# Expert loops of a routed feed-forward layer: four gate banks and buffers instead of two, rows transposed two slots ahead, the down product two slots behind

## The chip, the cores and the metric

The kernel runs on one core of one Trainium2 chip. The metric is the device time of one execution in microseconds (us); the median of several is compared. The engines are named as the profile names them: PE is TensorE (PEld its weight loads), DVE is VectorE, ACT is ScalarE, POOL is GpSimd, SP is SyncE, which here only issues DMAs.

## The reference

Three layers run one after the other on x of 16 sequences x 256 tokens x 128 features, in float32: an expert layer, windowed attention, and the same expert layer again, each added to x.

```python
x = x + 0.5 * ffn(layernorm(x)); x = x + attention(layernorm(x)); x = x + 0.5 * ffn(layernorm(x))
# ffn, E = 8 experts, K = 2 chosen for each token, HID = 256
_, top_k_idx = top_k(logits, K)              # logits: rms-normalised row times router_w
gate0 = einsum('bld,ehd->bleh', x, gating_w[:, 0])
gate1 = einsum('bld,ehd->bleh', x, gating_w[:, 1])
act = gelu(gate0) * gate1
out = einsum('bleh,ehd,ble->bld', act, linear_w, combine)   # combine: weights of the 2 chosen experts, else 0
```

## The kernel before

Each expert layer is done by sorting. GpSimd scatters every normalised row twice, once for each chosen expert, to a table `xs_rows` in HBM that has a region for each expert. The regions are cut into blocks of 128 rows, which the code calls slots; SLOTS is 72, enough for any routing, so both expert loops run 72 slots, whatever the data are. One slot belongs to one expert. The expert loop, `ffn(ph)`, is written once for each engine, and the engines meet by semaphores alone. What a slot s takes:

1. SP, line 294: one DMA loads the slot's 128 rows from `xs_rows` into entry s mod 8 of the ring XS (XRING = 8). From the second turn of the ring on, SP first waits for `ys_out[r]` (line 292), that is, until the scatter of slot s - 8, which read the row numbers that lie in the same entry (and the result in entry r of YO), has landed. SP issues each load as soon as this is so.
2. PE, line 501, `transpose_in`: turns the rows into PSUM (XTP). ACT, line 780, copies them to SBUF (XST).
3. DVE, line 1029, `gate_columns`: copies the expert's 512 gate columns to WG, three slots ahead.
4. PE, line 512, `gates`: four 128x128x128 products in float32 into the bank HPS; the trace has two records for each, eight in a slot.
5. ACT, line 785: GELU of the first half, into GA. DVE, line 1020, `gate`: times the second half, into AV.
6. PE, line 526, `down`: two products with AV as the weights, four records in a slot, into YPS.
7. DVE, line 1036, `result`: copies YPS to YO. POOL, line 389: an indirect DMA scatters the 128 result rows to `ys_rows`, by the row numbers in the last column of the XS entry.

Each engine works through its instructions in the order written. Before the change PE's step for slot s is: transposition of slot s + 1, gates of slot s, down product of slot s - 1, and then the load of slot s's weight offset from SBUF into a register (line 504, `load_offset`), which the down product of that slot uses. DVE's step is gate product of slot s + 1, result of slot s, gate columns of slot s + 3. ACT's is rows of slot s + 1, GELU of slot s. XST, GA, AV, WG, HPS, XTP and YPS have two buffers each. In the text T(s), G(s), D(s) are the transposition, gates and down product of slot s on PE, and YO(s) is its result copy on DVE. Slots are counted from 0 in each loop; the n-th record of a line gives its slot.

The first expert loop runs from about 128 us of the profiled execution to 265 us, attention up to about 610 us, and the second expert loop from 636 us to 772 us. What lies outside the loops is not touched.

Of the kernel before, what the change touches and what calls it, by code (L numbers as in the profile page):

```python
# [20 lines left out]
ALU = mybir.AluOpType  # L21
ACT = mybir.ActivationFunctionType
AX_X = mybir.AxisListType.X

P = 128
# [15 lines left out]
E, HID, TOPK = 8, 256, 2  # L41
GW = 2 * HID
EW = GW + 2 * D
REGION = NSEQ * L + P
RING = 4
XRING = 2 * RING

SLOTS = -(-((NSEQ * L * TOPK + E * (P - 1)) // P) // XRING) * XRING
SPARE = SLOTS - NSEQ * L * TOPK // P + 1
# [9 lines left out]
def need(eng, sem, value):  # L59

    if not (isinstance(value, int) and value <= 0):
        eng.wait_ge(sem, value)
# [31 lines left out]
def macaron(nc, x, wq, bq, wk, bk, wv, bv, wo, bo, rscale, rw, experts, pes, consts, picks, out):  # L94
# [8 lines left out]
    with ExitStack() as ctx:  # L103
        def sb(name, shape, dt=F32):
            return ctx.enter_context(nc.sbuf_tensor(name, shape, dt))
# [6 lines left out]
        EXP = sb("EXP", [P, E * EW])  # L112
# [7 lines left out]
        o = 0  # L120
# [49 lines left out]
        ROWI, WOFI, TAILI = sb("ROWI", [P, SLOTS], I32), sb("WOFI", [P, SLOTS], I32), sb("TAILI", [P, E], I32)  # L170

        XS = sb("XS", [P, XRING, D + 1])
        XST = [sb(f"XST{i}", [P, P]) for i in range(2)]
        GA = [sb(f"GA{i}", [P, HID]) for i in range(2)]
        AV = [sb(f"AV{i}", [P, HID]) for i in range(2)]
        WG = [sb(f"WG{i}", [P, GW]) for i in range(2)]
# [288 lines left out]
        def _(pe):  # L465
            offsets = [pe.alloc_register(f"weight_offset{r}") for r in range(RING)]

# [25 lines left out]
            def ffn(ph):  # L493
                b = SLOTS * ph
                pe.wait_ge(table_ready, ph + 1)

                def transpose_in(s, r, rounds):

                    pe.wait_ge(xs_in[r], 16 * (rounds + 1 + SLOTS // XRING * ph))

                    pe.transpose(XTP[r % 2], XS[:, r, 0:D], IDN).then_inc(xt_done, 1)  # L501

                def load_offset(s, r):
                    pe.load(offsets[r % RING], WOFI[0:1, bass.ds(s, 1)])

                def gates(s, r):


                    pe.wait_ge(xst_ready, b + s + 1)
                    pe.wait_ge(wg_ready, b + s + 1)  # L510
                    for c in range(GW // P):
                        ins = pe.matmul(HPS[r % 2][:, c * P:(c + 1) * P], WG[r % 2][:, c * P:(c + 1) * P],  # L512
                                        XST[r % 2][:, :], start=True, stop=True)
                    ins.then_inc(h_done, 1)

                def down(s, r):


                    pe.wait_ge(av_ready, b + s + 1)
                    if isinstance(s, int) and s == SLOTS - 1:  # L520
                        pe.wait_ge(yo_ready, b + s - 1)

                    o = nc.s_assert_within(pe.snap(offsets[r % RING]), min_val=0, max_val=(E - 1) * EW,
                                           skip_runtime_bounds_check_because=BOUNDED)
                    for c in range(2):
                        ins = pe.matmul(YPS[r % 2], AV[r % 2][:, c * P:(c + 1) * P],  # L526
                                        EXP[:, bass.ds(o + (GW + c * D), D)], start=(c == 0), stop=(c == 1))
                    ins.then_inc(y_done, 1)

                def step(i, r):  # L530

                    s = i * XRING + r
                    last = isinstance(s, int) and s == SLOTS - 1
# [6 lines left out]
                    if last:  # L540
                        down(s, r)

                transpose_in(0, 0, 0)
                for r in range(XRING):
                    step(0, r)
                with pe.Fori(1, SLOTS // XRING - 1) as i:
                    for r in range(XRING):
                        step(i, r)
                for r in range(XRING):
                    step(SLOTS // XRING - 1, r)  # L550


            def strip(a):
                return slice(a * ROWS32, (a + 1) * ROWS32)
# [211 lines left out]
        def _(act):  # L766
# [7 lines left out]
            def ffn(ph):  # L774
                b = SLOTS * ph

                def rows(s, r):
                    act.wait_ge(xt_done, b + s + 1)
                    need(act, h_done, b + s - 1)
                    act.copy(XST[r % 2][:, :], XTP[r % 2]).then_inc(xst_ready, 1)  # L780

                def gelu(s, r):
                    act.wait_ge(h_done, b + s + 1)
                    need(act, av_ready, b + s - 1)
                    act.activation(GA[r % 2][:, :], HPS[r % 2][:, 0:HID], ACT.Gelu_apprx_tanh).then_inc(gelu_done, 1)  # L785
# [8 lines left out]
                rows(0, 0)  # L794
# [91 lines left out]
        def _(dve):  # L886
# [126 lines left out]
            def ffn(ph):  # L1013
                b = SLOTS * ph

                def gate(s, r):
                    dve.wait_ge(gelu_done, b + s + 1)

                    need(dve, y_done, b + s - 1)
                    dve.tensor_tensor(AV[r % 2][:, :], HPS[r % 2][:, HID:GW], GA[r % 2][:, :], ALU.mult)\  # L1020
                        .then_inc(av_ready, 1)

                def gate_columns(s, r):


                    dve.load(offsets[r % RING], WOFI[0:1, bass.ds(s, 1)])
                    o = nc.s_assert_within(dve.snap(offsets[r % RING]), min_val=0, max_val=(E - 1) * EW,
                                           skip_runtime_bounds_check_because=BOUNDED)
                    dve.tensor_copy(WG[r % 2][:, :], EXP[:, bass.ds(o, GW)]).then_inc(wg_ready, 1)  # L1029

                def result(s, r, i):

                    dve.wait_ge(y_done, b + s + 1)

                    need(dve, ys_out[r], 16 * (i + SLOTS // XRING * ph))
                    dve.tensor_copy(YO[:, r, :], YPS[r % 2]).then_inc(yo_ready, 1)  # L1036

                def ffn_round(i):

                    for r in range(XRING):  # L1040
                        s = i * XRING + r
# [10 lines left out]
                gate_columns(0, 0)  # L1052
                gate_columns(1, 1)
                gate(0, 0)
                gate_columns(2, 2)
                ffn_round(0)
                with dve.Fori(1, SLOTS // XRING - 1) as i:
                    ffn_round(i)
                ffn_round(SLOTS // XRING - 1)

            def combine(g):

# [179 lines left out]
```

## Time and profile before

| | us |
|---|---|
| median of 3 runs | 794.05 (787.74 to 794.35) |
| the profiled execution | 800.25 |
| its span, first to last instruction | 797.8 |
| first expert loop, T(0) to the end of the last down product | 128.5 to 262.5 |
| second expert loop, likewise | 636.6 to 770.2 |

The profile is one execution that took 6 us more than the median. A row of the groups of instructions or of the timeline names line, engine, operation and tiles written and read; the bracket at the end is the engine's idle time before it and what ended it. The ends of PE's matmuls are modelled, so starts are the better mark.

### The profile page before, as it was taken

How to read it: one execution, taken by the hardware profiler on the slowest of the kernel's cores; microseconds unless marked ns; L12 is line 12 of the kernel's file. 1: busy time of each engine (PE TensorE's matmuls, PEld its weight loads, DVE VectorE, ACT ScalarE, POOL GpSimd, SP SyncE). 2: the span in 40 equal slices, each digit the busy share in tenths (PEclk: the TensorE clock that was granted, in tenths of full speed). 3: DMA queues.
4: the chain of work that ended last, by engine and by line, in shares of the span. 5: the costliest groups of instructions: out<-in, count | busy, mean ns of one | idle time of the engine just before them, and what ended most of it. 6: DMA issues, size and time to landing. Idle time of an engine off the chain costs nothing.

```text
span 797.8 us, 22475 instructions
## 1 busy us (share of the span) xinstructions
PE 545.3 (68%) x8018; PEld 481.7 (60%) x8019; DVE 442.4 (55%) x1524; ACT 237.5 (30%) x576; POOL 378.1 (47%) x439
## 2 busy tenths in 40 slices
PE   1605015888989178987888787879784189997950
PEld 1504014888878066876767676767663088887840
DVE  6716162555555535777666666655424446655547
ACT  1101101333333123553434343433222023333313
POOL 8765566555545231334444444452504735554540
PEclk9999999999999559999989899998956599999985
DMA  9311122222222211111121211111100222222229
GB/s 292 108 50 37 44 64 57 68 76 73 75 67 67 66 44 45 36 46 52 33 58 36 58 33 35 33 32 29 45 5 18 74 60 75 78 73 66 73 84 275
DMA packets 62859, 52.64 MB, mean 66 GB/s; under 512 B 9153, under 2 KB 56001, under 8 KB 62657
## 3 DMA queue, kind: packets, MB, share of 16 engines
q1 hardware_dynamic: 54080, 33.68, 16.1%
q0 software_dynamic: 8704, 17.91, 6.7%
q8 instruction: 54, 0.88, 0.5%
q14 instruction: 21, 0.16, 0.1%
HBM read 24.67 MB, written 21.64 MB: 58 GB/s over the span
## 4 chain that ended last, share of the span: by engine, by line
PE 54%; DVE 21%; issue 9%; another core or an unknown queue 5%; POOL 4%; DMA 3%; SPq 2%; ACT 2%; DVEq 0%; POOLq 0%; ACTq 0%
PE PS L512 16%; PE PS L526 9%; PE PS L580 4%; PE PS L713 4%; PE PS L574 3%; DVE X L1074 3%; PE PS L570 3%; PE PS L716 3%; POOL xs_rows L373 3%; DVE MB L1102 3%; PE PS L501 3%; PE PS L665 2%; DVE BT L956 2%; PE PS L659 1%
## 5 line engine op out<-in xcount | busy, mean ns | idle before, releaser
L389 POOL DMA_INDIRECT ys_rows<-YO,XS x144 | 139.4, 968 | 130.0 <-DVE YO L1036 67.9
L512 PE MATMUL PS<-XST,WG 128*128 128x128 f32 x1152 | 161.2, 284 | 7.1 <-DVE WG L1029 5.6
L373 POOL DMA_INDIRECT xs_rows<-XN,IDX x128 | 126.7, 990 | 55.7 <-issue 34.9
L512 PEld LDWEIGHTS PS<-XST,WG 128*128 128x128 f32 x1152 | 142.3, 194 | 14.8 <-ACT XST L780 8.1
L1020 DVE TENSOR_TENSOR AV<-PS,GA 128x256 f32<-128x256 f32 x144 | 61.0, 423 | 114.0 <-ACT GA L785 88.0
L1102 DVE TENSOR_REDUCE MB<-PS 128x8 f32<-128x1024 f32 x64 | 77.9, 1217 | 50.9 <-PE PS L570 42.0
L526 PE MATMUL PS<-EXP,AV 128*128 x576 | 90.1, 279 | 18.6 <-DVE AV L1020 18.6
L574 PE MATMUL PS<-QM,K 32*128 32x128 f32 x1024 | 85.3, 311 | 13.1 <-DVE MB L1102 13.0
L785 ACT ACTIVATE GA<-PS 128x256 f32<-128x256 f32 x144 | 55.4, 385 | 119.8 <-PE PS L512 85.6
L526 PEld LDWEIGHTS PS<-EXP,AV 128*128 128x128 f32 x576 | 75.9, 192 | 22.0 <-issue 21.7
L574 PEld LDWEIGHTS PS<-QM,K 32*128 32x128 f32 x1024 | 72.3, 212 | 20.3 <-issue 20.3
L580 PE MATMUL PS<-MT,PICKS 32*128 32x128 f32 x1024 | 80.5, 312 | 1.7 <-issue 1.4
L580 PEld LDWEIGHTS PS<-MT,PICKS 32*128 32x128 f32 x1024 | 73.1, 220 | 9.2 <-issue 8.1
L412 POOL TENSOR_TENSOR QM<-QS,CN 128x256 f32<-128x256 f32 x64 | 37.2, 611 | 76.4 <-ACT QS L824 76.4
L501 PE MATMUL PS<-CN,XS 128*128 128x128 f32 x144 | 43.4, 301 | 42.4 <-DMA XS<-xs_rows 40.2
L1029 DVE COPY WG<-EXP 128x512 f32 x144 | 63.5, 442 | 14.7 <-issue 12.2
L780 ACT COPY XST<-PS 128x128 f32<-128x128 f32 x144 | 38.2, 266 | 112.1 <-PE PS L501 106.1
L809 ACT ACTIVATE PT<-PS 128x1024 f32<-128x1024 f32 x64 | 62.7, 1019 | 22.8 <-PE PS L574 11.5
L570 PE MATMUL PS<-K,QM 32*128 32x128 f32 x768 | 64.2, 298 | 1.1 <-issue 1.1
L570 PEld LDWEIGHTS PS<-K,QM 32*128 32x128 f32 x768 | 56.0, 209 | 2.2 <-issue 1.6
L1112 DVE RECIPROCAL RDEN<-PS 128x128 f32<-128x128 f32 x32 | 30.6, 955 | 46.5 <-PE PS L716 44.6
L713 PE MATMUL PS<-PT,VM 128*32 128x64 f32 (+1 forms) x1536 | 45.5, 250 | 13.3 <-issue 10.8
(140 smaller groups left out, 800.6 us busy)
## 6 DMA issues: line engine op xcount, KB each, us to landing
XS<-xs_rows SPq DMA_DIRECT2D x144, 64.5 KB
VM<-VM SPq DMA_DIRECT2D x32, 160.0 KB, 2.6
YG<-ys_rows SPq DMA_DIRECT2D x16, 256.0 KB, 3.3
XN<-ys_rows SPq DMA_DIRECT2D x16, 256.0 KB, 5.0
EXP<-experts SPq DMA_DIRECT2D x1, 3072.0 KB, 11.8
ys_rows<-YO,XS POOLq DMA_INDIRECT x144
X<-x SPq DMA_DIRECT2D x4, 512.0 KB, 6.2
xs_rows<-XN,IDX POOLq DMA_INDIRECT x128
```

The costliest lines, as they stand in the source:

```text
L373: pool.indirect_dma_start(xs, bass.IndirectOffsetOnAxis(ap=IDX[:, place, c, i:i + 1], axis=0), XN[:, c, place, i, :], None).then_inc(scatt ...
L389: pool.indirect_dma_start(ys, bass.IndirectOffsetOnAxis(ap=XS[:, r, D:D + 1].bitcast(U32), axis=0), YO[:, r, :], None).then_inc(ys_out[r], 16)
L501: pe.transpose(XTP[r % 2], XS[:, r, 0:D], IDN).then_inc(xt_done, 1)
L512: ins = pe.matmul(HPS[r % 2][:, c * P:(c + 1) * P], WG[r % 2][:, c * P:(c + 1) * P], XST[r % 2][:, :], start=True, stop=True)
L526: ins = pe.matmul(YPS[r % 2], AV[r % 2][:, c * P:(c + 1) * P], EXP[:, bass.ds(o + (GW + c * D), D)], start=(c == 0), stop=(c == 1))
L570: return pe.matmul(ABANK[a % 2][:, v * P:(v + 1) * P], queries(t, a, v), window(t, a, v), start=True, stop=True)
L574: return pe.matmul(BBANK[a][:, v * P:(v + 1) * P], window(t, a, v), queries(t, a, v), start=(v == 0), stop=False, skip_group_check=True)
L580: return pe.matmul(BBANK[a][:, v * P:(v + 1) * P], SEL[strip(a), pick, :], MT[strip(a), :], start=False, stop=True, skip_group_check=True)
L713: pe.matmul(out, columns(w, b, h), weighted_by(h, b, r), start=(h == 0), stop=(h == HQ - 1))
L809: return act.activation(PT[t % 2][:, 2 * half:2 * half + 2, :], PS[:, 2 + 2 * half:4 + 2 * half, :], ACT.Exp)
L1029: dve.tensor_copy(WG[r % 2][:, :], EXP[:, bass.ds(o, GW)]).then_inc(wg_ready, 1)
L1102: return dve.tensor_reduce(out, PS[:, 0:2, :].rearrange("p a (v k) -> p a v k", k=P), AX_X, ALU.max, negate=True)
```

## The change

LAG = 2 is new. HPS, XST, GA, AV and WG get four buffers (RING = 4); HPS takes PSUM banks 0 to 3, XTP banks 4 and 5. PE's step for slot s becomes: transposition of slot s + 2, load of slot s's weight offset, gates of slot s, down product of slot s - 2. DVE's step becomes gate product of slot s, result of slot s - 2, gate columns of slot s + 3; ACT's becomes rows of slot s + 2, GELU of slot s. Waits for a free buffer look back four slots instead of two, and three waits are added that the order no longer implies: XTP free before a transposition, YPS free before a down product, WG free before the column copy. The rings XS and YO keep eight entries, and the code of SP and POOL is the same.

```diff
+LAG = 2
-        XST = [sb(f"XST{i}", [P, P]) for i in range(2)]
+        XST = [sb(f"XST{i}", [P, P]) for i in range(RING)]
...
-        HPS = [PS[:, i, :] for i in range(2)]
-        XTP = [PS[:, 2 + i, 0:P] for i in range(2)]
+        HPS = [PS[:, i, :] for i in range(RING)]
+        XTP = [PS[:, RING + i, 0:P] for i in range(2)]
...
                 def transpose_in(s, r, rounds):
                     pe.wait_ge(xs_in[r], 16 * (rounds + 1 + SLOTS // XRING * ph))
-
+                    need(pe, xst_ready, b + s - 1)
                     pe.transpose(XTP[r % 2], XS[:, r, 0:D], IDN).then_inc(xt_done, 1)
...
                     pe.wait_ge(av_ready, b + s + 1)
-                    if isinstance(s, int) and s == SLOTS - 1:
-                        pe.wait_ge(yo_ready, b + s - 1)
+                    need(pe, yo_ready, b + s - 1)
...
-                    if not last:
-                        transpose_in(s + 1, (r + 1) % XRING, i + (r + 1) // XRING)
+                    if not (fixed and s + LAG >= SLOTS):
+                        transpose_in(s + LAG, (r + LAG) % XRING, i + (r + LAG) // XRING)
+                    load_offset(s, r)
                     gates(s, r)
-                    if not (isinstance(s, int) and s == 0):
-                        down(s - 1, (r - 1) % XRING)
-                    load_offset(s, r)
+                    if not (fixed and s < LAG):
+                        down(s - LAG, (r - LAG) % XRING)
...
                 def step(s, r):
-                    if not (isinstance(s, int) and s == SLOTS - 1):
-                        rows(s + 1, r + 1)
+                    if not (isinstance(s, int) and s + LAG >= SLOTS):
+                        rows(s + LAG, r + LAG)
                     gelu(s, r)
...
-                        if not (fixed and s + 1 >= SLOTS):
-                            gate(s + 1, r + 1)
-                        result(s, r, i)
+                        gate(s, r)
+                        if not (fixed and s < LAG):
+                            result(s - LAG, (r - LAG) % XRING, i if r >= LAG else i - 1)
                         if not (fixed and s + 3 >= SLOTS):
                             gate_columns(s + 3, r + 3)
```

PE's order at the first step of its loop body (r = 0; ISA and REGISTER_ALU rows compute addresses or values to wait for; the number at a tile is the buffer), before:

```order
L501 MATMUL PS<-CN,XS 128x128 [waits xs_in1]
L509 ISA
L512 MATMUL PS<-XST0,WG0 128x128 [waits wg_ready,xst_ready]
L512 MATMUL PS<-XST0,WG0 128x128 x3
L523 ISA [waits av_ready]
L526 MATMUL PS<-EXP,AV1 128x128
L526 ISA
L526 MATMUL PS<-EXP,AV1 128x128
L504 ISA
L504 TENSOR_LOAD WOFI
```

and in the changed kernel:

```order
L63 ISA [waits xs_in2]
L502 MATMUL PS<-CN,XS 128x128 [waits xst_ready]
L505 ISA
L505 TENSOR_LOAD WOFI
L513 MATMUL PS<-XST0,WG0 128x128 [waits wg_ready,xst_ready]
L513 MATMUL PS<-XST0,WG0 128x128 x3
L520 REGISTER_ALU
L63 REGISTER_ALU [waits av_ready]
L523 ISA [waits yo_ready]
L526 MATMUL PS<-EXP,AV2 128x128
L526 ISA
L526 MATMUL PS<-EXP,AV2 128x128
```

The transposition is of ring entry 2 instead of 1, the down product of the slot two back (AV2 of four, where AV1 of two was the slot before), and the register load has moved from behind the down product to between transposition and gates.

DVE's order around two result copies early in the first loop (the ring entry of YO is the number in ys_out), before:

```order
L1020 TENSOR_TENSOR AV0<-PS,GA0 128x256 [waits y_done,gelu_done]
L1036 COPY YO<-PS 128x128 [waits ys_out1,y_done]
L1026 ISA
L1026 TENSOR_LOAD WOFI
L1027 ISA
L1029 COPY WG0<-EXP 128x512
```

and in the changed kernel:

```order
L1021 TENSOR_TENSOR AV3<-PS,GA3 128x256 [waits y_done,gelu_done]
L1037 COPY YO<-PS 128x128 [waits ys_out1,y_done]
L1027 TENSOR_LOAD WOFI [waits h_done]
L1028 ISA
L1030 COPY WG2<-EXP 128x512
```

The result copy of slot 1 stood behind the gate product of slot 2 and now stands behind that of slot 3.

## Rows read from the trace of the kernel before

**Rows 1.** The page of the kernel before: whole program, then 40 slices of its span.

```profile
PE 545.3 (68%) x8018; PEld 481.7 (60%) x8019; DVE 442.4 (55%) x1524; ACT 237.5 (30%) x576; POOL 378.1 (47%) x439
...
PE   1605015888989178987888787879784189997950
```

**Rows 2.** Busy time in both expert loops and in a stretch behind the first.

```profile
core 0: us, PE busy (x) PEld busy (x) DVE busy (x) ACT busy (x) POOL busy (x), PEclk, DMA share, GB/s
128.50:262.50 134.00, 118.59 (x936) 110.25 (x936) 74.84 (x214) 45.76 (x146) 69.14 (x71) 1.00 0.25 69
636.60:770.20 133.60, 120.18 (x936) 110.99 (x936) 75.34 (x215) 44.39 (x144) 69.37 (x72) 0.98 0.25 70
265.00:270.00 5.00, 0.00 (x0) 0.00 (x0) 0.35 (x2) 0.00 (x0) 0.47 (x1) 0.50 0.39 117
```

**Rows 3.** Waits in the first expert loop (its start included).

```profile
PE PS L501 <- DMA XS<-xs_rows: 22.5, 2, 22.2
...
PE PS L526 <- DVE AV L1020: 8.6, 8, 1.7
...
PEld PS L512 <- ACT XST L780: 6.0, 7, 1.1
...
PE PS L512 <- DVE WG L1029: 3.9, 6, 0.9
```

**Rows 4.** Timeline, 190.7 to 196.6 us: slots 33 to 36 of the first loop.

```profile
start us, us, engine line op out<-in xcount [idle before <-releaser]
...
190.72 0.33 PE L501 MATMUL PS<-CN,XS 128*128 128x128 f32 x1
...
190.94 1.13 PE L512 MATMUL PS<-XST,WG 128*128 128x128 f32 x8
...
192.35 0.27 PE L501 MATMUL PS<-CN,XS 128*128 128x128 f32 x1
...
192.46 1.11 PE L512 MATMUL PS<-XST,WG 128*128 128x128 f32 x8
192.52 0.42 DVE L1020 TENSOR_TENSOR AV<-PS,GA 128x256 f32<-128x256 f32 x1 [0.31 <-PE PS L526]
...
192.87 0.28 DVE L1036 COPY YO<-PS 128x128 f32<-128x128 f32 x1
...
193.85 0.27 PE L501 MATMUL PS<-CN,XS 128*128 128x128 f32 x1
...
193.94 0.96 POOL L389 DMA_INDIRECT ys_rows<-YO,XS  x1 [0.53 <-issue]
193.96 1.11 PE L512 MATMUL PS<-XST,WG 128*128 128x128 f32 x8
195.39 0.39 ACT L785 ACTIVATE GA<-PS 128x256 f32<-128x256 f32 x1 [2.46 <-PE PS L512]
...
195.81 0.42 DVE L1020 TENSOR_TENSOR AV<-PS,GA 128x256 f32<-128x256 f32 x1 [2.17 <-ACT GA L785]
...
196.15 0.28 DVE L1036 COPY YO<-PS 128x128 f32<-128x128 f32 x1
...
196.39 0.48 PE L526 MATMUL PS<-EXP,AV 128*128 x2 [1.32 <-DVE AV L1020]
```

**Rows 5.** Timeline of SyncE, 196.5 to 197.2 us: the load into the ring entry of slot 33.

```profile
196.70 0.33 SPq L294 DMA_DIRECT2D XS<-xs_rows  x1
```

**Rows 6.** Timeline of SyncE, 126.6 to 128 us: the first two loads.

```profile
126.77 1.06 SPq L294 DMA_DIRECT2D XS<-xs_rows  x2
```

**Rows 7.** Timeline, 128.4 to 133.6 us: the first three slots.

```profile
128.54 0.45 PE L501 MATMUL PS<-CN,XS 128*128 128x128 f32 x1 [22.22 <-DMA XS<-xs_rows]
...
133.27 0.54 PE L512 MATMUL PS<-XST,WG 128*128 128x128 f32 x3
```

**Rows 8.** The register load of the weight offset, first loop.

```profile
L504 PEldq TENSOR_LOAD <-WOFI x72: 297/302/493, 129.4 to 260.9; - x72
L504 PEldq FUSED_REGOPS  x56: 37/37/42, 145.8 to 245.9; - x56
```

More of the change, by code:

```diff
@@ L172, in macaron @@
         XS = sb("XS", [P, XRING, D + 1])
-        XST = [sb(f"XST{i}", [P, P]) for i in range(2)]
-        GA = [sb(f"GA{i}", [P, HID]) for i in range(2)]
-        AV = [sb(f"AV{i}", [P, HID]) for i in range(2)]
-        WG = [sb(f"WG{i}", [P, GW]) for i in range(2)]
+        XST = [sb(f"XST{i}", [P, P]) for i in range(RING)]
+        GA = [sb(f"GA{i}", [P, HID]) for i in range(RING)]
+        AV = [sb(f"AV{i}", [P, HID]) for i in range(RING)]
+        WG = [sb(f"WG{i}", [P, GW]) for i in range(RING)]
         YO = sb("YO", [P, XRING, D])
@@ L511, in gates @@
                     for c in range(GW // P):
-                        ins = pe.matmul(HPS[r % 2][:, c * P:(c + 1) * P], WG[r % 2][:, c * P:(c + 1) * P],
-                                        XST[r % 2][:, :], start=True, stop=True)
+                        ins = pe.matmul(HPS[r % RING][:, c * P:(c + 1) * P], WG[r % RING][:, c * P:(c + 1) * P],
+                                        XST[r % RING][:, :], start=True, stop=True)
                     ins.then_inc(h_done, 1)
@@ L525, in down @@
                     for c in range(2):
-                        ins = pe.matmul(YPS[r % 2], AV[r % 2][:, c * P:(c + 1) * P],
+                        ins = pe.matmul(YPS[r % 2], AV[r % RING][:, c * P:(c + 1) * P],
                                         EXP[:, bass.ds(o + (GW + c * D), D)], start=(c == 0), stop=(c == 1))
@@ L532, in step @@
                     s = i * XRING + r
-                    last = isinstance(s, int) and s == SLOTS - 1
-                    if not last:
-                        transpose_in(s + 1, (r + 1) % XRING, i + (r + 1) // XRING)
+                    fixed = isinstance(s, int)
+                    if not (fixed and s + LAG >= SLOTS):
+                        transpose_in(s + LAG, (r + LAG) % XRING, i + (r + LAG) // XRING)
+                    load_offset(s, r)
                     gates(s, r)
-                    if not (isinstance(s, int) and s == 0):
-                        down(s - 1, (r - 1) % XRING)
-                    load_offset(s, r)
-                    if last:
-                        down(s, r)
-                transpose_in(0, 0, 0)
+                    if not (fixed and s < LAG):
+                        down(s - LAG, (r - LAG) % XRING)
+                for s in range(LAG):
+                    transpose_in(s, s, 0)
                 for r in range(XRING):
@@ L550, in ffn @@
                     step(SLOTS // XRING - 1, r)
+                for s in range(SLOTS - LAG, SLOTS):
+                    down(s, s % XRING)
             def strip(a):
@@ L778, in rows @@
                     act.wait_ge(xt_done, b + s + 1)
-                    need(act, h_done, b + s - 1)
-                    act.copy(XST[r % 2][:, :], XTP[r % 2]).then_inc(xst_ready, 1)
+                    need(act, h_done, b + s - RING + 1)
+                    act.copy(XST[r % RING][:, :], XTP[r % 2]).then_inc(xst_ready, 1)
                 def gelu(s, r):
                     act.wait_ge(h_done, b + s + 1)
-                    need(act, av_ready, b + s - 1)
-                    act.activation(GA[r % 2][:, :], HPS[r % 2][:, 0:HID], ACT.Gelu_apprx_tanh).then_inc(gelu_done, 1)
+                    need(act, av_ready, b + s - RING + 1)
+                    act.activation(GA[r % RING][:, :], HPS[r % RING][:, 0:HID], ACT.Gelu_apprx_tanh).then_inc(gelu_done, 1)
                 def step(s, r):
-                    if not (isinstance(s, int) and s == SLOTS - 1):
-                        rows(s + 1, r + 1)
+                    if not (isinstance(s, int) and s + LAG >= SLOTS):
+                        rows(s + LAG, r + LAG)
                     gelu(s, r)
                 act.activation(TINY[:, :], BQ[:, :], ACT.Gelu_apprx_tanh).then_inc(act_step, 1)
-                rows(0, 0)
+                for s in range(LAG):
+                    rows(s, s)
                 for s in range(RING):
@@ L1017, in gate @@
                     dve.wait_ge(gelu_done, b + s + 1)
-                    need(dve, y_done, b + s - 1)
-                    dve.tensor_tensor(AV[r % 2][:, :], HPS[r % 2][:, HID:GW], GA[r % 2][:, :], ALU.mult)\
+                    need(dve, y_done, b + s - RING + 1)
+                    dve.tensor_tensor(AV[r % RING][:, :], HPS[r % RING][:, HID:GW], GA[r % RING][:, :], ALU.mult)\
                         .then_inc(av_ready, 1)
                 def gate_columns(s, r):
+                    need(dve, h_done, b + s - RING + 1)
                     dve.load(offsets[r % RING], WOFI[0:1, bass.ds(s, 1)])
@@ L1028, in gate_columns @@
                                            skip_runtime_bounds_check_because=BOUNDED)
-                    dve.tensor_copy(WG[r % 2][:, :], EXP[:, bass.ds(o, GW)]).then_inc(wg_ready, 1)
+                    dve.tensor_copy(WG[r % RING][:, :], EXP[:, bass.ds(o, GW)]).then_inc(wg_ready, 1)
                 def result(s, r, i):
@@ L1051, in ffn @@
                 dve.wait_ge(e_loaded, 16)
[L1052 to L1055, printed above, removed]
+                for s in range(3):
+                    gate_columns(s, s)
                 ffn_round(0)
-                with dve.Fori(1, SLOTS // XRING - 1) as i:
+                ffn_round(1)
+                with dve.Fori(2, SLOTS // XRING - 1) as i:
                     ffn_round(i)
                 ffn_round(SLOTS // XRING - 1)
+                for s in range(SLOTS - LAG, SLOTS):
+                    result(s, s % XRING, SLOTS // XRING - 1)
             def combine(g):
```

## Prediction

> **What bounds the kernel now.** I read the page first: PE is the busiest engine, 68% of the span, and the slices show it at 8 and 9 tenths in the two expert loops, slices 7 to 13 and 33 to 39 [rows 1]. The change touches nothing else, so I went on to the busy time of those two stretches. The loops take 134.0 and 133.6 us, and PE is busy for 118.6 and 120.2 us of them at the full clock; DVE, the next, for 75 us [rows 2]. Then the timeline of a few slots. Between two transpositions there are 192.35 to 193.85, that is 1.50 us, where nothing is late [rows 4]: this is what a slot's 13 matmul records cost PE. 72 slots of it are 108 us, so a loop loses 26 us, 0.36 us a slot. The waits say to whom: PE waits 8.6 us for DVE's gate product before a down product, and its gates wait some 10 us for copied rows or gate columns; for rows from HBM it waits at the very start alone, 2 times, 22.2 us of the 22.5 before the first slot [rows 3]. One such loss is in the timeline: the gates of slot 36 start at 193.96, those of slot 35 had started 1.5 us before, but ACT's GELU of slot 35 begins at 195.39 after 2.46 us of idleness, the gate product follows at 195.81, and PE stands for 1.32 us before the down product [rows 4]. The change is aimed at this: with a slot more between gates and down product such a delay of 1.3 us would be covered by the next 1.5 us of PE work.
>
> So PE with late hand-overs bounds the loop, and the loads are hidden. The question is by how much.
>
> **The ring of eight.** A load into an XS entry waits until the scatter of the slot that had it eight before has landed. This makes a loop of work through five engines, and the changed order puts more PE work into it. Its links, from rows:
>
> a. Gates to result. G(34) starts at 190.94, YO(33) at 192.87 [rows 4]: 1.93 us. Between them lie the gates, GELU, the gate product and, side by side with these, the down product that DVE copies; the copy stands behind the gate product in DVE's queue, so the gate product sets it.
> b. Result to scatter: 192.87 to 193.94 [rows 4], 1.07 us.
> c. Scatter to next load of the entry: 193.94 to 196.70 [rows 4, 5], 2.76 us, in which the scatter lands in HBM and SP, woken by it, reads the row number and issues.
> d. Load to transposition. The first load is issued at 126.77 [rows 6] and T(0), which waited for it, starts at 128.54 [rows 7]: 1.8 us.
> e. Transposition to the gates behind it in the same step: 190.72 to 190.94 [rows 4], 0.22 us.
>
> Before, YO(s) follows G(s + 1), which stands behind T(s + 2). A turn of the ring is thus T(s + 2), e, a, b, c, d, T(s + 8): 0.22 + 1.93 + 1.07 + 2.76 + 1.8 = 7.8 us for six slots, 1.30 us a slot, below the 1.50 us that PE needs. The ring hides.
>
> After, YO(s) follows G(s + 2), which stands behind T(s + 4). The same chain then has to fit between T(s + 4) and T(s + 8): four slots. The register load of the weight offset is in it as well now, because it stands between the transposition and the gates: 0.30 us, with 0.04 us for its address [rows 8]. So a turn is 7.8 + 0.34 = 8.1 us for four slots, **2.03 us a slot**, against 134.0/72 = 1.86 us now. The ring becomes the bound, and everything that the larger lag was to hide is hidden behind a longer wait for DMAs.
>
> **The rest of the change, part by part.** Four buffers of HPS, XST, GA, AV and WG: no instruction is added, and the waits for a free one look back to work that is long done. The three added waits: XTP free (the copy of slot s - 2 came a step and more earlier), YPS free (YO(s - 2) precedes the gate product of slot s + 1 in DVE's queue, and PE reaches D(s) behind G(s + 2)), WG free (the gates of the slot four back). Each costs an instruction of PE's or DVE's sequencer, some 0.04 us like the address row of [rows 8]; on DVE there is room for it, on PE it is in the wait for the rows; if that cover goes they are 0.1 us a slot. Queued behind the transposition that now waits for rows are PE's gates and the down product; behind those, the whole chain, which is what makes the turn. Where PE is not waiting, inside a group of four, the register load may cost up to its 0.30 us a slot, since only the transposition is queued ahead of it instead of the down product's four records; nothing shows which part. Bounds 0 and 0.30; I take 0.05, since most of a group's time is spent behind queued gates.
>
> On the register load the Trainium skill speaks the other way. By "TensorE: Matmul & The Clock Gate", table at its head, TensorE has a queue of 64 instructions, so that its sequencer could run ahead and the load would cost nothing; a turn would then be 7.8 us and a slot 1.95, 10 us less in the sum. The rows before show the load beside running down products and can't decide it, and a sequencer that waits for rows has nothing ahead of it to hide the load behind.
>
> **The late hand-overs stay.** A delay like that at 195.39 lies on link a: YO(34) at 196.15 is 3.69 us after G(35) at 192.46 [rows 4], instead of 1.93. In a chain without slack it counts in full when it hits the chain that leads. PE loses 0.36 us a slot to them now. A turn holds four slots, and each of the four interleaved chains meets only part of them, but PE's order carries the delay of one over to the next. Bounds for a turn: 0 and 4 x 0.36 = 1.4 us; I take one slot's share, 0.4 us. Turn: 8.1 + 0.4 = 8.5 us.
>
> **The sum of a loop.** The first eight loads need no scatter. G(2) starts at 133.27, 4.7 us after T(0) [rows 7], and stays there; YO(0) now follows it, so T(8) is at 4.7 + 1.93 + 1.07 + 2.76 + 1.8 = 12.3 us. T(8) to T(68) are 15 turns, 15 x 8.5 = 127.5 us. T(69) to T(71) follow PE's pace, 3 x 1.55 = 4.6 us. Behind T(71) come the register load and gates of 69, 70 and 71 (0.6 + 2 x 1.5), the gate product of the last (1.93) and its down product (some 0.9, the 0.7 us of the row at 196.39 and its wait [rows 4] taken together): 6.4 us. Total 12.3 + 127.5 + 4.6 + 6.4 = 150.8 us against 134.0 and 133.6. Both loops: 2 x 17 = **34 us more**. The profiled execution would be 800.25 + 34 = 834; on the median, which is 6 us below it, **828 us**.
>
> Range of this case: with turns of 7.8 us (register load hidden as now, no delays) a loop is 12.3 + 117 + 4.6 + 6.1 = 140 us, +13 in both loops, 807. With turns of 8.1 + 1.0 us it is 159.8, +52, 846; with 1.4 us of delays, 165.8 and 858.
>
> **Rivals.**
> - The lag pays and the ring doesn't bind: faster. The mechanism is the cover for late hand-overs between G(s) and D(s). It decides if the chain from T(s + 4) to T(s + 8) takes under 4 x 1.5 = 6.0 us. Then a slot is 1.5 to 1.55 us, a loop 72 x 1.53 = 110 us, and the time 794 - 2 x 24 = 746. For it: all of PE's waits inside the loop are of this kind [rows 3]. Against it: links b, c and d alone are 5.6 us, and each is a row of a transfer or of the engine that issues it, not a wait for something that the change moves.
> - Both in balance, no change: a turn of 7.4 us. It needs 0.4 us less than the smallest sum of the links. 790 to 801.
> - The clock falls. With 2 us of waiting for rows in every turn PE may be granted half. Behind the first loop, where PE did nothing, it had 0.50 of its clock [rows 2], its level of 1.2 GHz; with gaps of up to 1.3 us in the loop it kept 1.00 there. At half clock the gates and the transposition ahead of them, about 1.1 us of the chain, double: turns of 9.6 us, a loop of some 167 us, 861 us. The Trainium skill says in "TensorE: Matmul & The Clock Gate", "HAM oscillation", that waits for DMAs between short bursts of products can make the clock fall each time; no row of this kernel shows so for gaps of 2 us.
>
> **How the numbers follow.** Ring-bound at full clock 0.77, clock falls 0.09 (both slower), faster 0.08, balance 0.06. A run of this kernel can tell a change from about 1%, 8 us. The low end of the range is that of the forecast's case, 806; the high end takes delays between its 1.0 and 1.4 us a turn, 854. Outside remain the fast case, half of the balance, and the clock. Slower by over 1%: 0.86; within: 0.06; faster: 0.08.
>
> **What the profile after would show.** The transposition becomes the row before which PE is idle, released by the DMA XS<-xs_rows, with 20 to 30 us in each loop where it had nothing but the start. T's come in groups of four, 1.5 us apart, then a gap of about 2 us, 8.1 us and more from group to group. Result to scatter stays 1.07 and scatter to load 2.8. The waits of PE for the gate product and for XST and WG are gone. I am wrong if PE waits for rows nowhere past the start (then the ring has slack that I have not seen), or if the transposition's wait is there but the loop is not longer; and wrong in size if the gates start 0.2 us behind a late transposition rather than 0.56.

## The result, and the profile after

The changed kernel takes 843.38 us (median of 10 runs, 837.55 to 849.53) against 794.24 us (10 runs, 787.74 to 806.20): a ratio of 1.064, 95% interval 1.059 to 1.069. It is slower by 49 us, as forecast in direction and by the forecast's mechanism; 828 us had been forecast, with 806 to 854 as the range. The ratios here and below leave out executions more than 1.5% above the fastest of the same kernel, the medians keep them.

The page of the changed kernel: busy times, two rows of its 40 slices, and the group of the transpositions (now line 502), whose last part is the idle time before them. To be set against [rows 1, 3]:

```profile
PE 552.9 (66%) x8018; PEld 479.2 (57%) x8019; DVE 443.7 (53%) x1524; ACT 241.7 (29%) x576; POOL 376.0 (45%) x439
...
PE   2513107788888448987978787879741787877750
...
PEclk9999999999999858999989999989875799999985
...
L502 PE MATMUL PS<-CN,XS 128*128 128x128 f32 x144 | 44.7, 311 | 81.5 <-DMA XS<-xs_rows 79.8
```

PE did the same work in a longer span, and stood 81.5 us before transpositions, 79.8 of them until rows had come from HBM. Some 40 us of that are the two starts, where it waits as before; the other 40 are new, some 20 in each loop.

Busy time in both expert loops, columns as in [rows 2]:

```profile
126.90:285.20 158.30, 128.24 (x936) 113.25 (x936) 74.53 (x213) 47.97 (x146) 68.02 (x71) 0.98 0.21 59
650.80:809.30 158.50, 127.01 (x936) 112.70 (x936) 75.44 (x213) 46.48 (x144) 67.88 (x71) 0.97 0.21 58
```

158.3 and 158.5 us, against 134.0 and 133.6: both loops together are 49 us longer, as much as the medians differ. The two profiled executions differ by less, 837.6 against 797.8 us of span: the stretch between the loops, which the change doesn't touch, took 365.6 us in this one and 374.1 us in the one before, at a granted clock of 0.86 against 0.83. In the loops the clock stayed at 0.98 and 0.97 of full.

Who waited, in the first loop without its start (engine, line, what it waited for: us in total, times, longest), against [rows 3]:

```profile
PE PS L502 <- DMA XS<-xs_rows: 19.1, 30, 1.9
...
PE PS L513 <- issue: 7.5, 30, 0.3
...
PE PS L513 <- ACT XST L780: 0.6, 2, 0.3
...
PE PS L513 <- DVE WG L1030: 0.3, 1, 0.3
```

The waits for the gate product before a down product (8.6 us before) have no row any more, and those for copied rows and gate columns are down from 10 us to about one. The change did what it was made for. In their place stands a wait for the DMA that was hidden, before 30 of the first loop's transpositions. The row "issue" is time in which PE's gates waited for nothing that the profile shows, 30 times 0.25 us: it has no row of that size before, and it stands where the register load now is, between a transposition and its gates. With the load moved back (below) the row is gone.

One turn of the ring in the timeline (T(33) is the first row) and the load that SyncE issued in it:

```profile
195.41 0.32 PE L502 MATMUL PS<-CN,XS 128*128 128x128 f32 x1 [0.39 <-DMA XS<-xs_rows]
...
195.99 1.13 PE L513 MATMUL PS<-XST,WG 128*128 128x128 f32 x8 [0.26 <-issue]
...
197.41 0.27 PE L502 MATMUL PS<-CN,XS 128*128 128x128 f32 x1
...
197.57 0.42 DVE L1021 TENSOR_TENSOR AV<-PS,GA 128x256 f32<-128x256 f32 x1 [1.42 <-PE PS L526]
...
197.92 0.28 DVE L1037 COPY YO<-PS 128x128 f32<-128x128 f32 x1
...
198.99 0.96 POOL L390 DMA_INDIRECT ys_rows<-YO,XS  x1 [1.59 <-DVE YO L1037]
198.99 0.27 PE L502 MATMUL PS<-CN,XS 128*128 128x128 f32 x1
...
201.31 0.32 PE L502 MATMUL PS<-CN,XS 128*128 128x128 f32 x1 [0.53 <-DMA XS<-xs_rows]
...
201.89 1.13 PE L513 MATMUL PS<-XST,WG 128*128 128x128 f32 x8 [0.26 <-issue]
...
203.90 0.33 PE L502 MATMUL PS<-CN,XS 128*128 128x128 f32 x1 [0.43 <-DMA XS<-xs_rows]
```

```profile
202.03 0.24 SPq L295 DMA_DIRECT2D XS<-xs_rows  x1
```

T(33) starts at 195.41, G(31) at 195.99 (link e, 0.58), YO(29) at 197.92 (a, 1.93), its scatter at 198.99 (b, 1.07), the load of slot 37 into the same entry at 202.03 (c, 3.04), T(37) at 203.90 (d, 1.87). The five add up to 8.49 us, and 203.90 - 195.41 is 8.49 us: there is no slack in this turn of the chain, and it carries four slots. T(34) and T(35), the two transpositions between that follow at 197.41 and 198.99 without a wait, show that PE could have gone on.

### The profile page after: what moved, and what is told of

Read it like the earlier page. It is cut to its first block, busy times and chain, and to the rows that moved or that the text cites. A ratio compares the mean times of both kernels' runs of the same rounds, so it can differ in the third digit from the quotient of the medians.

```text
span 837.6 us, 22667 instructions
## 1 busy us (share of the span) xinstructions
PE 552.9 (66%) x8018; PEld 479.2 (57%) x8019; DVE 443.7 (53%) x1524; ACT 241.7 (29%) x576; POOL 376.0 (45%) x439
## 4 chain that ended last, share of the span: by engine, by line
PE 36%; DVE 19%; DMA 16%; issue 14%; another core or an unknown queue 5%; POOL 4%; SPq 2%; ACT 2%; DVEq 1%; POOLq 0%; ACTq 0%
PE PS L513 8%; DMA ys_rows<-YO,XS 8%; DMA XS<-xs_rows 6%; PE PS L580 4%; PE PS L713 3%; PE PS L574 3%; DVE X L1076 3%; DVE MB L1104 3%; PE PS L570 3%; POOL xs_rows L374 3%; PE PS L526 2%; PE PS L716 2%; PE PS L665 2%; PE PS L502 2%
## 5 line engine op out<-in xcount | busy, mean ns | idle before, releaser
L513 PE MATMUL PS<-XST,WG 128*128 128x128 f32 x1152 | 166.4, 290 | 18.1 <-issue 13.7
L513 PEld LDWEIGHTS PS<-XST,WG 128*128 128x128 f32 x1152 | 146.7, 199 | 33.5 <-issue 30.7
L502 PE MATMUL PS<-CN,XS 128*128 128x128 f32 x144 | 44.7, 311 | 81.5 <-DMA XS<-xs_rows 79.8
L785 ACT ACTIVATE GA<-PS 128x256 f32<-128x256 f32 x144 | 55.2, 383 | 145.9 <-PE PS L513 127.5
L574 PE MATMUL PS<-QM,K 32*128 32x128 f32 x1024 | 82.8, 301 | 14.3 <-DVE MB L1104 13.8
L574 PEld LDWEIGHTS PS<-QM,K 32*128 32x128 f32 x1024 | 69.2, 202 | 21.8 <-issue 20.1
L580 PE MATMUL PS<-MT,PICKS 32*128 32x128 f32 x1024 | 76.4, 300 | 1.0 <-issue 0.7
L502 PEld LDWEIGHTS PS<-CN,XS 128*128 128x128 f32 x144 | 21.1, 146 | 94.9 <-issue 82.3
L580 PEld LDWEIGHTS PS<-MT,PICKS 32*128 32x128 f32 x1024 | 69.2, 209 | 8.9 <-issue 7.8
```

Source lines behind the costliest of these rows:

```text
L513: ins = pe.matmul(HPS[r % RING][:, c * P:(c + 1) * P], WG[r % RING][:, c * P:(c + 1) * P], XST[r % RING][:, :], start=True, stop=True)
L574: return pe.matmul(BBANK[a][:, v * P:(v + 1) * P], window(t, a, v), queries(t, a, v), start=(v == 0), stop=False, skip_group_check=True)
L580: return pe.matmul(BBANK[a][:, v * P:(v + 1) * P], SEL[strip(a), pick, :], MT[strip(a), :], start=False, stop=True, skip_group_check=True)
```

## The experiments

All are compared with the kernel before, run beside them on the same chip; its median differed from session to session (784.9 to 800.1 us), so ratios are what to read. "A slot" is the mean distance of transpositions from T(8) to T(64), first and second loop, in the one profiled execution of each; a turn's slots are the entries of the ring less the slots of lag on both sides. The brackets are 95% intervals.

| kernel | slots in a turn | a slot, us | ratio to before |
|---|---|---|---|
| before | 8 - 2 = 6 | 1.84, 1.84 | 1 |
| changed | 8 - 4 = 4 | 2.19, 2.20 | 1.064 (1.059 to 1.069) |
| ring12: changed, rings of 12 | 12 - 4 = 8 | 1.85, 1.81 | 1.006 (1.002 to 1.011) |
| before_ring12: before, rings of 12 | 12 - 2 = 10 | 1.83, 1.83 | 0.995 (0.991 to 0.999) |
| load_back: changed, register load back | 4 | 2.05, 2.08 | 1.039 (1.032 to 1.046) |
| lag3: changed, lag of three | 8 - 6 = 2 | 4.63, 4.67 | 1159.23 us, one run |
| t1d2: down lag alone, register load back | 8 - 3 = 5 | 1.95, 1.98 | 1.013 (1.009 to 1.017) |
| t1d2_ring12: the same, rings of 12 | 12 - 3 = 9 | 1.85, 1.90 | 1.011 (1.005 to 1.018) |
| ring24_lag3: lag of three, rings of 24 | 24 - 6 = 18 | 1.81, 1.74 | 1.023 (1.013 to 1.032) |
| ring12_y3: ring12, three YPS buffers | 8 | 1.89, 1.91 | 1.016 (1.008 to 1.023) |
| ring12_one: ring12, gates as one product | 8 | 1.67, 1.72 | 0.983 (0.977 to 0.989) |
| before_one: before, gates as one product | 6 | 1.74, 1.77 | 0.973 (0.966 to 0.980) |
| ring12_half: ring12, half the down product | 8 | 1.86, 1.90 | 1.017 (1.010 to 1.024) |
| before_half: before, half the down product | 6 | 1.93, 1.80 | 1.020 (1.010 to 1.030) |

### Is it the ring?

**Rings of 12** in the changed kernel:

```diff
-XRING = 2 * RING
+XRING = 3 * RING
```

> The changed kernel with rings XS and YO of 12 entries instead of 8. Theory (the ring of eight is the bound): a turn of 8.7 us as the changed kernel has it now spans 12 - 4 = 8 slots, 1.1 us a slot, so PE's pace of 1.5 to 1.65 us a slot returns, a loop takes 110 to 120 us, and with the late hand-overs covered the time is 745 to 770 us, faster than before. Rival (the register load ahead of the gates and the added waits cost the time): it stays within 1% of the changed kernel, 835 to 850 us. A third, that the late hand-overs are not covered by the lag: about 794 us.

The 49 us are gone: 797.45 us, 1.006 of before. The loops take 136.9 and 133.9 us, and PE waits for rows only once after the start, for 0.4 us:

```profile
126.40:263.30 136.90, 119.94 (x936) 111.94 (x936) 70.23 (x214) 42.41 (x146) 70.24 (x71) 0.97 0.23 68
629.70:763.60 133.90, 117.87 (x936) 109.62 (x936) 70.04 (x214) 40.92 (x144) 70.20 (x71) 0.97 0.24 70
```

```profile
PE PS L526 <- DVE YO L1037: 14.2, 13, 2.7
...
PE PS L502 <- DMA XS<-xs_rows: 0.4, 1, 0.4
PE PS L513 <- DVE WG L1030: 0.3, 1, 0.3
```

So the ring is the cause of the loss; the register load and the added waits, which this kernel still has, cost that much only where the ring is the bound. What is left beside before_ring12 (0.995, below) is 1%. But the gain did not come, and the expected 745 to 770 us were missed: the time is that of the expectation's third case, in which the lag doesn't cover the late hand-overs. More on that below.

**Rings of 12 in the kernel before**, same edit.

> The kernel before with rings of 12 entries. Theory: its ring of eight gave six slots for a turn of 7.8 us and hid behind PE, so more entries change nothing: 786 to 802 us, within 1% of before. Rival (the ring costs the kernel before as well, by turns lengthened by late hand-overs): more than 1% faster, down to 780.

794.59 us, ratio 0.995: within 1%, as for a ring that hides. The kernel before loses half a percent to it at the most likely (interval 0.1 to 0.9%).

**A lag of three**, rings of 8:

```diff
-LAG = 2
+LAG = 3
```

> The changed kernel with a lag of three on both sides, rings of 8. Theory: a turn of 8.7 us now spans 8 - 6 = 2 slots, 4.35 us a slot; 31 turns of 8.7 from T(8) to T(70) and some 23 us around them are 293 us a loop, 159 more than before, time about 1110 us (1080 to 1140). Rival (no ring bound; order or waits of PE): a few per cent from the changed kernel, 800 to 880 us.

1159.23 us. Order and waits of PE are nearly those of the changed kernel; only the slots in a turn fell from four to two, and a slot went from 2.2 to 4.65 us. This is the sharpest of the tests, though a single run: the same order with rings of 24 (below) takes 796.70 us. The expected 1110 was 49 us too low (its range ended at 1140), and the windows and one turn of the timeline say why:

```profile
126.60:442.60 316.00, 198.31 (x936) 175.91 (x936) 76.59 (x214) 47.97 (x146) 68.73 (x71) 0.70 0.10 29
810.50:1128.80 318.30, 192.93 (x936) 175.47 (x936) 76.37 (x214) 46.48 (x144) 68.59 (x71) 0.70 0.10 29
```

```profile
PE PS L502 <- DMA XS<-xs_rows: 108.4, 41, 4.7
```

```profile
201.01 0.42 PE L502 MATMUL PS<-CN,XS 128*128 128x128 f32 x1
...
201.22 1.92 PE L513 MATMUL PS<-XST,WG 128*128 128x128 f32 x8
201.25 0.29 DVE L1037 COPY YO<-PS 128x128 f32<-128x128 f32 x1
...
202.33 0.96 POOL L390 DMA_INDIRECT ys_rows<-YO,XS  x1 [5.79 <-DVE YO L1037]
...
206.97 0.47 PE L502 MATMUL PS<-CN,XS 128*128 128x128 f32 x1 [3.37 <-DMA XS<-xs_rows]
```

PE waits for rows up to 4.7 us at a time in this loop, and its granted clock in the loops is 0.70, a mean of stretches at 1.00 and at 0.50: here the four gate products take 1.92 us instead of 1.13. A turn is 9.3 us instead of 8.7; from T(8) to T(70) the 31 turns took 286.1 and 289.3 us instead of the expected 270, which is 35 of the 49 us. Of the links only the one from gates to result grew by more than 0.1 us, from 2.0 to 2.7 on the mean. It is the rival of the falling clock, which the changed kernel with waits of at most 2.1 us did not meet.

**The register load back** behind the down product, rings of 8:

```diff
-                    load_offset(s, r)
                     gates(s, r)
                     if not (fixed and s < LAG):
                         down(s - LAG, (r - LAG) % XRING)
+                    load_offset(s, r)
```

> The changed kernel with the register load of the weight offset back behind the down product, rings of 8. Theory: a turn is 0.3 us shorter, 15 turns in each loop, so 9 to 11 us less than the changed kernel: 832 to 835 us. Rival (the moved load is the main cost): 800 us or less.

826.09 us, ratio 1.039. The loops:

```profile
126.60:275.20 148.60, 118.19 (x936) 110.81 (x936) 76.60 (x214) 48.08 (x146) 67.90 (x70) 0.99 0.22 62
644.00:796.00 152.00, 118.64 (x936) 111.21 (x936) 76.50 (x214) 46.60 (x144) 68.44 (x71) 0.97 0.21 61
```

148.6 and 152.0 us, together 16 less than the changed kernel's, where 9 to 11 were expected; the median of 826.09 us is 17 below the changed kernel's and outside the expected 832 to 835. The load was in the chain, as forecast, and about a third of the loss of 49 us hangs on where it stands. The median distance of gates behind their transposition fell from 0.44 and 0.46 to 0.16 us. Over the turns of slots 8 to 55 the mean turn fell by 0.56 us: 0.26 of it here, and 0.29 between the issue of the load of rows and the transposition (2.33 to 2.04 us). The forecast had counted 0.34.

**The down lag alone**, rows one slot ahead as before (the register load behind the down product; LAG is replaced by AHEAD = 1 and BEHIND = 2 in all places):

```diff
-                    if not (fixed and s + LAG >= SLOTS):
-                        transpose_in(s + LAG, (r + LAG) % XRING, i + (r + LAG) // XRING)
+                    if not (fixed and s + AHEAD >= SLOTS):
+                        transpose_in(s + AHEAD, (r + AHEAD) % XRING, i + (r + AHEAD) // XRING)
```

> The changed kernel with rings of 8, rows transposed one slot ahead as before, the down product two slots behind, and the register load behind the down product. Ring theory: a turn of 7.9 to 8.4 us for 8 - 3 = 5 slots, 1.58 to 1.68 us a slot, under PE's pace of 1.77, so the ring nearly hides: 786 to 806 us. If instead each slot of lag costs about half of what both cost (24 us of 49), it is 810 to 820 us.

Its ratio is 1.013. The median of 811.11 us lies in the range of the other theory, but beside a before of 800.11 us, so the loss is 11 us and not the 25 that half the loss would be. The profiled execution, of 816.27 us, is the longest of the ten. In it five slots at 1.96 us are a turn of 9.8 us, longer than the changed kernel's 8.75, because the link from gates to result takes 3.0 us on the mean instead of 2.0; and PE still waits for rows in the loop:

```profile
PE PS L502 <- DMA XS<-xs_rows: 20.2, 21, 3.1
```

**The same with rings of 12** (XRING = 3 * RING added):

> Rows transposed one slot ahead, down product two behind, register load behind the down product, rings of 12. Ring theory: what the same order lost with rings of 8 (11 us over before) was the ring; a turn of 9.8 us for 12 - 3 = 9 slots is 1.09 us a slot, so 788 to 802 us. If the loss was the down lag itself, it stays at 805 to 815 us.

791.92 us is in the expected range, but the kernel before, run beside it, is 784.93, and the ratio 1.011 is not to be told from the 1.013 with rings of 8. A slot fell from 1.96 to 1.87 us, but the first of these is from that longest execution. What this order loses can't be put down to the ring by these runs.

### Why does the lag not pay without the ring?

Where nothing waits, PE's records put a slot at 1.50 us and less (the shortest distance of two transpositions is 1.45). No kernel with these products came near it on the mean. The rival that had priced the covered hand-overs at 746 us rested on those 1.50 us.

The timeline of the kernel with rings of 12 shows what is late:

```profile
183.41 0.27 PE L502 MATMUL PS<-CN,XS 128*128 128x128 f32 x1
...
183.72 0.27 ACT L780 COPY XST<-PS 128x128 f32<-128x128 f32 x1 [0.30 <-PE PS L502]
...
184.69 0.61 PE L526 MATMUL PS<-EXP,AV 128*128 x4
...
185.13 0.27 PE L502 MATMUL PS<-CN,XS 128*128 128x128 f32 x1
...
185.24 1.06 PE L513 MATMUL PS<-XST,WG 128*128 128x128 f32 x8
...
186.14 0.61 PE L526 MATMUL PS<-EXP,AV 128*128 x4
...
187.00 0.29 DVE L1037 COPY YO<-PS 128x128 f32<-128x128 f32 x1 [1.23 <-PE PS L526]
...
187.72 0.27 ACT L780 COPY XST<-PS 128x128 f32<-128x128 f32 x1 [2.45 <-PE PS L502]
```

T(32) at 183.41 is copied by ACT 0.31 us later. D(28) has its four records from 184.69, T(33) its one at 185.13; PE's later records go on at full pace. Yet DVE, idle, starts to copy D(28)'s result at 187.00, and ACT, idle for 2.45 us for PE alone, copies T(33) at 187.72, 2.6 us after it. By the records, the semaphore updates of PE's products reach both engines late, and then several together. Over all slots, ACT's copy starts 0.38 and 0.41 us after the transposition in the kernel before (medians of both loops), 0.36 and 0.38 in the changed kernel, where PE pauses for rows, and 1.35 and 1.62 with rings of 12. These medians hold copies that stood in ACT's own queue as well. Where ACT was idle before the copy, it started more than 0.8 us after the transposition in 21 of 106 cases before, in none of 140 in the changed kernel, and in 38 of 84 with rings of 12. So late copies are the more frequent in the kernel whose order lets PE's records run on. But they don't go with the pace: before and ring12 both take 1.81 to 1.85 us a slot. Nor can the trace tell a late update from a record that is early, that is, from products done later than their records say; no run separates the two. The late GELU of [rows 4] has the same look: ACT idle for 2.46 us for PE, whose gate records had started by 192.46 and lasted 1.11 us.

Six kernels tried this further.

**Three YPS buffers**, since PE now waited 14 us in the first loop for the result copy of two slots before. HPS has three banks for it, which the order allows:

```diff
-        HPS = [PS[:, i, :] for i in range(RING)]
-        XTP = [PS[:, RING + i, 0:P] for i in range(2)]
-        YPS = [PS[:, 6 + i, 0:D] for i in range(2)]
+        HPS = [PS[:, i, :] for i in range(3)]
+        XTP = [PS[:, 3 + i, 0:P] for i in range(2)]
+        YPS = [PS[:, 5 + i, 0:D] for i in range(3)]
...
-                    need(pe, yo_ready, b + s - 1)
+                    need(pe, yo_ready, b + s - 2)
```

> The changed kernel with rings of 12 and three YPS buffers (three HPS banks instead of four, which needs no wait; ACT's loop body is 12 slots for it), so that a down product waits for the result copy of three slots before instead of two. In the run with rings of 12 alone the ring had gone and the time was that of before, with PE waiting 11 us in the first loop for result copies. Theory Y (the added wait for YPS has taken the ring's place): 745 to 775 us. Theory P (PE's own pace, with semaphore updates that come late when it runs closed up, is 1.77 us a slot, whatever waits are left): 788 to 800 us.

810.30 us, ratio 1.016: no gain. The wait for result copies is gone, and PE stands before the down product for the gate product instead:

```profile
PE PS L526 <- DVE AV L1021: 14.9, 13, 1.8
```

So the added wait had not by itself taken the ring's place. The time is above theory P's range as well; the edit also takes a bank from HPS, and no run shows what that costs.

**A lag of three with rings of 24** (LAG = 3, XRING = 6 * RING, and DVE's loop over the middle rounds, of which none is left, taken out):

> A lag of three on both sides with rings of 24. Ring theory: 24 - 6 = 18 slots for a turn of 10 us, so the 1159 us that this lag took with rings of 8 fall to PE's pace. Theory P: more cover buys nothing, 790 to 812 us. Theory H (hand-overs that two slots of lag don't cover): under 785 us.

796.70 us beside 784.93, ratio 1.023. From 1159 us, with the same order, to this by the length of the ring alone; and three slots of cover buy no more than two or one. 790 to 812 us was theory P's range.

**The gates as one product** of 512 columns with the rows as weights, with rings of 12 and in the kernel before. The gates come out transposed, so these two don't compute the layer:

```diff
-                    for c in range(GW // P):
-                        ins = pe.matmul(HPS[r % RING][:, c * P:(c + 1) * P], WG[r % RING][:, c * P:(c + 1) * P],
-                                        XST[r % RING][:, :], start=True, stop=True)
+                    ins = pe.matmul(HPS[r % RING], XST[r % RING][:, :], WG[r % RING][:, :], start=True, stop=True)
```

> The changed kernel with rings of 12 and the gates as one product of 512 columns, rows as the weights, instead of four of 128 columns: the columns streamed stay the same, PE has two weight loads and matmul records a slot for the gates instead of eight. The gates come out with rows on partitions, so the result is not the layer's; everything behind works on the same shapes. Theory P1 (late updates come with the number of PE instructions): they go, the lag then covers what is left, a slot takes 1.45 to 1.6 us, 735 to 765 us. Theory P2 (they come with the columns streamed, or with the waits between engines): 785 to 800 us.

> The kernel before with the gates as one product of 512 columns, rows as the weights (so the result is not the layer's). Theory P1 (late updates come with the number of PE instructions): a slot falls from 1.85 to about 1.5 us, 744 to 765 us. Theory P2: 785 to 800 us, as before.

784.89 and 777.76 us, ratios 0.983 and 0.973. One long product in place of four short ones with the same columns helps, by 15 and 22 us beside 800.11. Whether it is by the fewer products, by the fewer weight loads or by the changed roles of the operands isn't separated. Neither range was met: the 35 to 60 us of theory P1 did not come, and the "nothing" of P2 is excluded too, by the ratios.

**Half the down product** (the second half of the hidden columns is left out of the result):

```diff
-                    for c in range(2):
+                    for c in range(1):
...
-                                        EXP[:, bass.ds(o + (GW + c * D), D)], start=(c == 0), stop=(c == 1))
+                                        EXP[:, bass.ds(o + (GW + c * D), D)], start=True, stop=True)
```

> The changed kernel with rings of 12 and only the first of the two down products, so the second half of the hidden columns is left out of the result. PE's recorded work falls by 0.22 us a slot, 32 us in 144 slots; nothing else changes. Theory P (PE's own pace bounds the loop once the ring doesn't; it really takes 1.8 us for what the records show as 1.45): the slot falls by 0.22 to 0.27 us and the time to 755 to 767 us. Theory H (hand-overs between engines bound it, and PE's work lies beside them): at most a third of it, 785 to 797 us.

> The kernel before with only the first down product (the second half of the hidden columns is left out of the result). Theory P: 755 to 768 us, as much less as with rings of 12 and a lag of two. Theory H: the hand-over of the gate product now has 0.22 us less PE work to hide behind, 780 to 797 us.

796.39 and 794.41 us, ratios 1.017 and 1.020: two of 13 records of each slot less, and nothing gained. One thing went the other way with the work, the granted clock in the loops:

```profile
126.35:262.80 136.45, 109.33 (x792) 101.32 (x792) 68.32 (x212) 41.91 (x146) 70.55 (x71) 0.93 0.24 68
628.10:765.40 137.30, 110.98 (x792) 102.63 (x792) 68.06 (x212) 40.09 (x144) 68.64 (x69) 0.90 0.23 67
```

0.93 and 0.90 where ring12 had 0.97 twice (and 0.95 and 0.96 in before_half, where the kernel before had 1.00 and 0.98). An estimate from these windows: the clock's missing part is 0.07 x 136 + 0.10 x 137 = 23 us of the two loops here and 8 us in ring12, so it can have hidden 15 us of gain at most, of the 32 that theory P asked for. This fells theory P in the form in which it was put, a pace of PE in proportion to its work, though by less than the times alone say. Theory H names the right range but no mechanism that more lag would not cover. What sets 1.75 to 1.9 us a slot, once the ring doesn't, stays open. The runs leave this: it isn't the ring, nor the depth of the lag, nor the YPS wait alone, nor in proportion the amount of the down product; late updates from PE are seen in every kernel that the ring doesn't bound, and the pace gives way a little to fewer and longer gate products. None of the twelve kernels beats the one before by more than 1%, except the two that change the gates' layout.

## Why the prediction was right, and where its sizes were off

**The ring becomes the bound: right.** It was found by adding links that all were rows of the profile before, and four kernels confirm it: four slots a turn give 2.2 us a slot, two give 4.65, eight and eighteen take the bound away.

**Links.** a and b were measured as forecast (1.93 and 1.07). The register load in e was right for the turn shown (0.34 more forecast; 0.58 instead of 0.22 found), but taking it out shortened the mean turn by 0.56 us. c and d were read from single rows that lie at their lower end: 2.76 and 1.8, where the turn above has 3.04 and 1.87. A turn without late updates was forecast at 8.1 us and is 8.5 in that example.

**Late hand-overs.** 0.4 us a turn were added. T(8) to T(68) took 130.8 and 131.7 us, so a turn was 8.72 and 8.78 on the mean, 0.6 us above the 8.1 of the links: the term was too small by 0.2 to 0.3. Nor does it lie where the forecast had it, on link a. The means of the links over the turns of slots 8 to 55 are e 0.40, a 2.0, b 1.15, c 2.9 and d 2.3 us. The largest excess, 0.5 us, is on d, which is 2.0 where PE stood waiting for the load (21 and 22 of the 48 turns of each loop) and longer where PE came to the transposition later.

**The sum of a loop**, forecast and measured (first, second loop): to T(8) 12.3, measured 13.5 and 14.1; fifteen turns 127.5, measured 130.8 and 131.7; T(68) to T(71) 4.6, measured 7.4 and 6.3; the end 6.4, measured 6.5 and 6.4 (by the starts of the transpositions in the timeline). Together 150.8 against 158.3 and 158.5. The mis-sized terms are the way to T(8) by 1 to 2 us (G(2) came 5.8 us after T(0), not 4.7), the turns by 3 to 4 us, and the 3 x 1.55 us "at PE's pace" by 2 to 3 us: I had transpositions in groups of four with a gap of 2 us behind each, but they are spread over the turn (195.41, 197.41, 198.99, 201.31, 203.90), and 30 of the 64 from T(8) on stand waiting in each loop. That picture of the groups was wrong. Twice 8 us too few in the loops is the distance from 34 to 49 us.

**The rest of the change: right to about 1%.** The changed kernel with rings of 12 keeps the buffers and the added waits and is at 1.006, where the kernel before with rings of 12 is at 0.995. The wait for YPS is felt there: PE stands 14.2 us of the first loop in it. But the time doesn't fall when a third buffer takes it away.

**Rivals.** "The lag pays" did not occur, and not by the ring alone: even without the ring it would not have. Its step from "nothing is late between two transpositions" to "this is what a slot costs PE" is the one that fell. "The clock falls" did not occur here, with waits of at most 2.1 us, and came true with a lag of three.

## What to carry to other kernels

Add up the turn of a ring that engines share, from the take of an entry to its next take with the DMAs between, and divide it by the entries less the slots of lag on both sides: whoever adds a slot of lag takes it from that number, and where the quotient then exceeds the pace without the ring, the turn sets the pace unless the ring is lengthened in the same edit. Before a stall of an engine is ascribed to its neighbour, look at when the update that it waited for was sent: an idle consumer beside a producer whose records run on at full pace is a wait that no order of the consumers was seen to shorten here.

## What the runs showed of the hardware that was not expected

- PE's records may run on at 1.45 to 1.50 us a slot while the updates that its products send come, by the trace, up to 2.7 us after the start of the record (ring12), several at once. Among the copies before which ACT was idle, 21 of 106, 0 of 140 and 38 of 84 started over 0.8 us after their transposition in the kernel before, the changed one and that with rings of 12. Whether the update is late or the record early isn't shown.
- With a lag of three PE was idle before transpositions for 108 and 117 us a loop, up to 4.7 and 5.8 us at a time, and the granted clock in the loops was 0.70; with 20 us a loop and up to 2.1 us at a time (the changed kernel) it was 0.97 to 0.98.
- With half the down product, 0.22 us of records less in each slot, the granted clock in the loops was 0.93 and 0.90 beside 0.97 of ring12.
- From the start of a scatter of 128 rows of 512 bytes to the first use of the rows of the load that waits for it were 4.9 us in the turn shown (3.04 + 1.87); the shortest over 96 turns of the changed kernel are 2.76 and 1.78 us.
- Two of 13 matmul records less in each slot made neither kernel faster: 1.020 of before, and 1.017 where rings of 12 alone had 1.006. Why is open.
